# Another order of the query tiles, and of the token tiles finished behind them, in a fused attention kernel on 8 cores

### What does this kernel compute?

```python
h = concatenate([tok(x), txt], axis=1)              # [8, 3264, 64]
h = h + attn(layernorm(h))                          # 8 heads of 8, 4 key heads, rotary, causal
h = h + ffn(layernorm(h))

# attn
scores = einsum('bhqd,bhkd->bhqk', q, k) / sqrt(HD) + causal
out = einsum('bhqk,bhkd->bhqd', softmax(scores), v) ; return out @ Wo.T
# ffn: the 1631 tokens with the largest router weight go through gelu(x w1 + b1) w2 + b2,
# scaled by their weight and added back; the others pass
...
```

### Which lines change?

Query tiles run in the order 0, 1, 2, 4, 6, 5, 3 and token tiles are finished in the order 0, 3, 2, 1, the last of them in `finish`. The heads of each of the other three are loaded as soon as the units that cover it are stored, and VectorE divides them inside the loop of maxima, 6 steps after the first step of the next unit. The side stages start 22 steps before the end and lie 5 or 6 steps apart (before: 20 steps, 3 apart). `FULL_PACE` goes from 1.1 to 1.0. The late loads of term rows go one place ahead in the queue.

```diff
+T_ORDER = (0, 1, 2, 4, 6, 5, 3)
+TILE_ORDER = (0, 3, 2, 1)
...
-FULL_PACE = 1.1
-
-SIDE_STEPS = 20
+FULL_PACE = 1.0
+STEPS_TO_LOAD = 6
+
+SIDE_STEPS = 22
+SIDE_AT = (0, 6, 11, 16, 21)
 LATE_TERMS = 3
+LATE_BEFORE = (0, 1, 2, 3, 4, 5, 6, 7, 8, 9)
...
-        UNITS = [(g, t) for t in range(QT) for g in range(GROUPS)]
+        UNITS = [(g, t) for t in T_ORDER for g in range(GROUPS)]
+        units_before = {m: 1 + max(u for u, (g, t) in enumerate(UNITS)
+                                   if Q_TILES[t][0] < (m + 1) * SPAN_T and sum(Q_TILES[t]) > m * SPAN_T) for m in TILE_ORDER}
...
-        side_from, side_every = len(STEPS) - SIDE_STEPS, 3
-        side_at = {side_from + side_every * n: [(stage, n - stage) for stage in (2, 1, 0) if 0 <= n - stage < CTILES - 1]
-                   for n in range(CTILES + 1)}
+        side_steps = [len(STEPS) - SIDE_STEPS + n for n in SIDE_AT]
+        side_at = {k: [(stage, n - stage) for stage in (2, 1, 0) if 0 <= n - stage < CTILES - 1] for n, k in enumerate(side_steps)}
...
+        transfers += [(place[units_before[m]] + SEND_AFTER + TILE, 2, m) for m in TILE_ORDER[:-1]]
         transfers.sort()
...
-        def maximum_reductions(dve):
+        def maximum_reductions(dve, invert_sums):
...
+            invert_at = {}
+            for i, m in enumerate(TILE_ORDER[:-1]):
+                k = min(len(STEPS) - 1, first_step[units_before[m]] + STEPS_TO_LOAD)
+                done = len(first_order) + sum(len(ops) for spots in slots_at[:k] for ops in spots)
+                invert_at.setdefault(done, []).append((i, m))
             for n, op in enumerate(order):
+                for i, m in invert_at.get(n, ()):
+                    invert_sums(i, m)
...
-                    if 1 <= n <= len(late):
-                        if late[n - 1]:
-                            load_term_rows(sp, split, *late[n - 1], LATE_TERMS)
+                    for item in late[LATE_BEFORE[n]:LATE_BEFORE[n + 1]] if n + 1 < len(LATE_BEFORE) else ():
+                        if item:
+                            load_term_rows(sp, split, *item, LATE_TERMS)
                         else:
                             store_parts(sp, split, CTILES - 1)
                     if kind == 0:
                         maximum_rows(sp, u)
+                    elif kind == 1:
+                        store(u)
                     else:
-                        if u == NU - GROUPS:
-                            for m in range(CTILES - 1):
-                                load_heads(nc, sp, m, NU - GROUPS, heads_out, attn, sums, heads_loaded, o_stored)
-                        store(u)
+                        load_heads(nc, sp, u, units_before[u], heads_out, attn, sums, heads_loaded, o_stored)
...
-                maximum_reductions(dve)
-                for m in range(CTILES - 1):
+                def invert_sums(i, m):
+                    if i == 0:
+                        dve.wait_ge(pads_set, 2)
                     dve.wait_ge(heads_loaded[m], 16 * 2 * HALVES)
                     nc.vector.reciprocal(sums[:, m], sums[:, m]).then_inc(sums_inverted, 1)
-                    dve.wait_ge(sums_inverted, m + 1)
+                    dve.wait_ge(sums_inverted, i + 1)
                     nc.vector.tensor_tensor(attn[:, m], attn[:, m], sums[:, m], ALU.mult).then_inc(attn_ready, 1)
...
+                maximum_reductions(dve, invert_sums)
...
-                load_heads(nc, sp, CTILES - 1, GROUPS * QT, heads_out, attn, sums, heads_loaded, o_stored)
+                load_heads(nc, sp, TILE_ORDER[-1], GROUPS * QT, heads_out, attn, sums, heads_loaded, o_stored)
```

More of the change, by code:

```diff
@@ L978, in maximum_reductions @@
                                         ALU.subtract).then_inc(split_ready, 1)
+            for i, m in invert_at.get(len(order), ()):
+                invert_sums(i, m)
         def copies_by(u):
@@ L1047, in _, with residual, square_centred @@
                     nc.vector.tensor_tensor(attn[:, m], attn[:, m], sums[:, m], ALU.mult).then_inc(attn_ready, 1)
-                def residual(m):
-                    dve.wait_ge(proj_ready, m + 1)
+                maximum_reductions(dve, invert_sums)
+                def residual(i):
+                    m = TILE_ORDER[i]
+                    dve.wait_ge(proj_ready, i + 1)
                     nc.vector.tensor_tensor(h2[:, m], proj_ps, h0[:, m * CT:(m + 1) * CT], ALU.add).then_inc(h2_ready, 1)
-                def square_centred(m):
-                    dve.wait_ge(centred_ready, m + 1)
+                def square_centred(i):
+                    m = TILE_ORDER[i]
+                    dve.wait_ge(centred_ready, i + 1)
@@ L1055, in square_centred, with copy_variance @@
                     nc.vector.tensor_copy(centred[:, m], centred_ps).then_inc(centred_copied, 1)
-                    dve.wait_ge(centred_copied, m + 1)
-                    if m >= 1:
-                        dve.wait_ge(var_ready, m)
+                    dve.wait_ge(centred_copied, i + 1)
+                    if i >= 1:
+                        dve.wait_ge(var_ready, i)
                     nc.vector.tensor_tensor(square, centred[:, m], centred[:, m], ALU.mult).then_inc(squared, 1)
-                def copy_variance(m):
-                    dve.wait_ge(var_ready, m + 1)
-                    nc.vector.tensor_copy(deviation[:, m], var_ps).then_inc(var_copied, 1)
+                def copy_variance(i):
+                    dve.wait_ge(var_ready, i + 1)
+                    nc.vector.tensor_copy(deviation[:, TILE_ORDER[i]], var_ps).then_inc(var_copied, 1)
@@ L1065, in _ @@
                 residual(0)
[L1066 to L1071, removed]
+                for i in range(CTILES - 1):
+                    if i + 1 < CTILES - 1:
+                        residual(i + 1)
+                    square_centred(i)
+                    if i >= 1:
+                        copy_variance(i - 1)
@@ L1236, in outputs, with project, centre @@
                         nc.tensor.sem_inc(o_ready, 1)
-                def project(m):
-                    if m == 0:
+                def project(i):
+                    if i == 0:
                         pe.wait_ge(max_used, len(order))
                     else:
[L1243 to L1251, removed]
+                        pe.wait_ge(h2_ready, i)
+                    pe.wait_ge(attn_ready, i + 1)
+                    nc.tensor.matmul(proj_ps, const("wo"), attn[:, TILE_ORDER[i]], start=True, stop=True).then_inc(proj_ready, 1)
+                def centre(i):
+                    pe.wait_ge(h2_ready, i + 1)
+                    if i >= 1:
+                        pe.wait_ge(centred_copied, i)
+                    nc.tensor.matmul(centred_ps, const("centre"), h2[:, TILE_ORDER[i]], start=True, stop=True).then_inc(centred_ready, 1)
                 def variance(m):
@@ L1385, in finish @@
         ROUNDS = len(DIGITS)
-        STRIPS_OUT = [(m, e) for m in range(CTILES) for e in range(HALVES)]
-        PIECES = [(m, slice(0, HALVES), ROWS) for m in range(CTILES - 1)]
-        PIECES += [(CTILES - 1, slice(0, 1), ROWS), (CTILES - 1, slice(1, 2), TXT // RUN)]
+        STRIPS_OUT = [(m, e) for m in TILE_ORDER for e in range(HALVES)]
+        PIECES = []
+        for i, m in enumerate(TILE_ORDER):
+            PIECES += [(i, slice(0, HALVES), ROWS)] if m < CTILES - 1 else [(i, slice(0, 1), ROWS), (i, slice(1, 2), TXT // RUN)]
         final_ready = [sem(f"final{n}_ready") for n in range(len(PIECES))]
@@ L1392, in finish @@
         piece_of = {}
-        for n, (m, es, rows) in enumerate(PIECES):
+        for n, (i, es, rows) in enumerate(PIECES):
             for e in range(es.start, es.stop):
-                piece_of[m, e] = n
+                piece_of[TILE_ORDER[i], e] = n
         strips_ps = count_ps[:, STRIPS:2 * STRIPS + 1]
@@ L1414, in _, with project, centre_tile @@
             def _(pe):
[L1415 to L1420, removed]
+                def project(i, _):
+                    pe.wait_ge(attn_ready, i + 1)
+                    nc.tensor.matmul(proj_ps[:, 0:CT], const("wo"), attn[:, TILE_ORDER[i]], start=True, stop=True).then_inc(proj_ready, 1)
+                def centre_tile(i, _):
                     pe.wait_ge(h2_ready, 1)
-                    nc.tensor.matmul(centred_ps[:, 0:CT], const("centre"), h2[:, m], start=True, stop=True).then_inc(centred, 1)
+                    nc.tensor.matmul(centred_ps[:, 0:CT], const("centre"), h2[:, TILE_ORDER[i]], start=True, stop=True).then_inc(centred, 1)
                 def variance(m, _):
@@ L1428, in variance, with route @@
                     nc.tensor.matmul(var_ps[:, 0:CT], const("mean"), square, start=True, stop=True).then_inc(var_ready, 1)
-                def route(m, _):
-                    pe.wait_ge(normed_ready, m + 1)
+                def route(i, _):
+                    pe.wait_ge(normed_ready, i + 1)
+                    m = TILE_ORDER[i]
                     for j in range(RUN):
@@ L1437, in route, with first @@
```

(51 more changed lines are left out.)

### What did one profiled run look like?

The page is one execution under the profiler, slowest core; times in us unless marked ns, Lnnn a source line. Parts: engine busy times, 40 slices in busy tenths (PEclk is TensorE's granted clock), DMA queues, the critical chain, the costliest instruction groups (busy, mean ns, idle before and its releaser), DMA issues. The chain is left out here.

```text
span 666.8 us, 13487 instructions; the slowest of 8 cores (660.7 to 666.8 us)
## 1 busy us (share of the span) xinstructions
PE 583.3 (87%) x5455; PEld 209.8 (31%) x5455; DVE 512.1 (77%) x604; ACT 453.0 (68%) x922; POOL 98.7 (15%) x174
## 2 busy tenths in 40 slices
PE   5999985577898989999999999999999999975992
PEld 1222433232332323233332332233333323322551
DVE  0456555899999999999999999999999661207376
ACT  1356242155877878888888888899889888772261
POOL 8003223221210201020010100100100010014001
PEclk9999897589999999999999999999999979995697
DMA  8900423021100000000000000000000020000001
GB/s 250 314 0 4 90 58 68 1 41 30 43 20 15 6 2 4 4 2 5 2 6 1 3 5 2 1 7 1 2 6 2 2 88 2 1 5 21 0 1 50
DMA packets 11709, 19.48 MB, mean 29 GB/s; under 512 B 2824, under 2 KB 9624, under 8 KB 11520
## 3 DMA queue, kind: packets, MB, share of 16 engines
q1 hardware_dynamic: 11216, 17.90, 10.1%
q10 hardware_dynamic: 432, 0.72, 0.4%
HBM read 14.86 MB, written 3.66 MB: 28 GB/s over the span
## 5 line engine op out<-in xcount | busy, mean ns | idle before, releaser
L1156 ACT ACTIVATE probs<-scores 128x512 f32<-128x512 f32 (+5 forms) x784 | 372.5, 538 | 92.1 <-PE scores L1200 82.4
L960 DVE TENSOR_REDUCE part_max<-max_scores 128x2 f32<-128x1024 f32 (+3 forms) x378 | 392.6, 1105 | 14.3 <-PE max_scores L907 10.1
L1227 PE MATMUL out_acc<-probs,v_keys 128*32 128x256 f32 (+3 forms) x2928 | 224.0, 378 | 0.4 <-POOL probs L1108 0.4
L907 PE MATMUL max_scores<-k_rows,q_rows 64*128 64x512 bf16 (+5 forms) x784 | 146.0, 371 | 28.0 <-DVE part_max L960 25.3
L1200 PE MATMUL scores<-q_rows,k_rows 64*128 64x512 bf16 (+5 forms) x784 | 160.8, 357 | 5.7 <-ACT probs L1156 4.6
L1200 PEld LDWEIGHTS scores<-q_rows,k_rows 64*128 64x128 bf16 (+1 forms) x784 | 54.7, 94 | 107.3 <-ACT probs L1156 85.5
L1227 PEld LDWEIGHTS out_acc<-probs,v_keys 128*32 128x32 f32 x2928 | 57.9, 108 | 93.1 <-issue 62.2
L907 PEld LDWEIGHTS max_scores<-k_rows,q_rows 64*128 64x128 bf16 (+1 forms) x784 | 37.6, 94 | 115.7 <-DVE part_max L960 79.4
L1108 POOL TENSOR_SCALAR_AFFINE_SELECT probs<-probs 128x256 f32<-128x256 f32 (+1 forms) x104 | 41.5, 402 | 166.6 <-ACT probs L1156 166.6
L668 DVE TENSOR_TENSOR gated<-gate,image_then_tokens 128x448 f32<-128x448 f32 x36 | 23.8, 706 | 35.5 <-ACT gate L613 31.6
L1085 POOL CAST max_split<-row_max 128x16 bf16<-128x16 f32 x12 | 2.4, 197 | 261.0 <-DVE row_max L924 261.0
(11 more groups left out here) (154 smaller groups left out, 329.3 us busy)
## 6 DMA issues: line engine op xcount, KB each, us to landing
image_then_tokens<-in_x SPq DMA_DIRECT2D x4, 754.0 KB, 15.2
image_then_tokens<-in_x SPq DMA_DIRECT2D x4, 580.0 KB, 13.3
q_rows<-q_parts_dram SPq DMA_DIRECT2D x36, 56.0 KB
consts<-in_constants SPq DMA_DIRECT2D x1, 1792.0 KB, 20.6
q_parts_dram<-q_st SPq DMA_DIRECT2D x7, 168.0 KB, 2.7
k_rows<-k_parts_dram SPq DMA_DIRECT2D x36, 28.0 KB
rotated_then_sums<-heads_dram SPq DMA_DIRECT2D x7, 112.0 KB
normed_then_heads<-heads_dram SPq DMA_DIRECT2D x7, 112.0 KB
```

The source lines that it names most:

```text
L907: last = nc.tensor.matmul(max_scores[to:to + m, n % M_RING, v, 0:keys], q_rows[half(v), g, p, q0:q0 + m], k_rows[half(v), g, k0:k0 + keys] ...
L960: nc.vector.tensor_reduce(part_max[0:m, u % 2, i, :, p, c], max_scores[0:m, n % M_RING, :, 0:keys], AX_X, ALU.max).then_inc(max_used, 1)
L1156: nc.scalar.activation(probs[0:keys, k % P_RING, s, o:width[t]], scores[0:keys, n % S_RING, o:width[t]], ACT.Exp, scale=float(HD) ** -0.5) ...
L1227: last = nc.tensor.matmul(out_acc[VW * s:VW * s + VW, lo:hi], v_keys[0:keys, g, j, v], probs[0:keys, k % P_RING, s, lo:hi], start=(j == 0 ...
```

### What were the times without the change?

| | before |
|---|---|
| median of 3 runs (range) | 669.61 us (667.88 to 670.72) |
| profiled execution | 668.75 us; span of its slowest core 666.8 us |
| spans of the 8 cores | 660.7 to 666.8 us |
| granted TensorE clock, core means | 0.936 to 0.948 |
| TensorE matmul busy | 583.3 us (87%) |
| VectorE busy | 512.1 us (77%) |
| ScalarE busy | 453.0 us (68%) |
| GpSimd busy | 98.7 us (15%) |

### What did the forecast say?

VectorE and ScalarE were taken to limit by turns between token stage and last stage; 10 + 3.6 + 0.7 - 6 - 7 - 2.5, about -1 to -2 us, gave 668 us, between 657 and 678.

### Faster or slower?

Slower: a run takes 1.4% more time than it did.

The changed kernel takes 677.84 us (677.26 to 679.85), the kernel before 668.75 us (665.94 to 670.72) beside it: a ratio of 1.0138, 95% interval 1.0108 to 1.0168. It is slower. The profiled execution's slowest core spans 678.0 us against 666.8; the medians of the eight spans are 673.1 and 664.6.

The account below looks back on a forecast made before the run.

Parts of the forecast that it names:

- two large gains: The starved stretch after about 314 us going, about 6 us, and wider side stages in the tail, about 7 us.
- The large maxima come too early: Tile 6's first unit needs 81.75 steps of maxima when some 56.5 exponential steps can be done: 10 us lost.
- the lag: At tile 6's first unit, exponentials 4 steps behind the old order's about 60.5: 10 us lost.
- The division in the full VectorE stream: Tile 0's division, 2.95 + 0.63 us, moves from the idle tail into the full VectorE stream: 3.6 us more.
- The side stages (projection, addition and normalization of finished token tiles) further apart: In the tail, five steps apart recovers most of the loss: about 7 us gained with the last steps.
- The stretch in which VectorE starves ScalarE is over sooner: After about 314 us, some 75 us at 0.84 against 0.91: about 6 us gained.
- The gentler pace of VectorE's work: A shorter last unit lets VectorE work later at a gentler pace: 2 to 3 us gained.
- A full token tile at the end: The last stage gets a full token tile instead of a part: 0.7 us more.
- the less likely ending: Side stages cost TensorE the same however spaced and the lag stays: 677 us; slower was given 0.31.

### Why was the prediction wrong?

The forecast was a small gain (668 us); the kernel lost 9 us (ratio 1.0138). The two causes are the new tile order and the division put into the loop of maxima. With both undone and the rest kept the kernel took 669.66 us against 669.53 before; with only the division taken out of the loop 673.38 us; with the new order alone 673.57 us. So the order costs about 4 us (ratios 1.0052 and 1.0057 in these two kernels) and the division about 4.5 us more.

The losses were foreseen, one of them too small; of the two large gains set against them one was not there, and the other came from somewhere else:

- **The large maxima come too early: 10 us forecast, 10 to 11 measured, a part of it clock.** From the first row maximum to the end of tile 2 the kernel takes 124.5 us instead of 113.2 (123.5 with the order alone), because VectorE must reduce tile 4's maxima during tile 2's exponentials, not the smaller ones of tile 3. The forecast counted the lag at tile 6's first unit; most of it stands already here, a tile earlier. Between 150 and 190 us VectorE is as good as full in both kernels (39.1 of 40 us before, 36.9 to 39.0 after, by core) and ScalarE falls from 28.7 to between 24 and 26 us of 40. That VectorE is the limit is read from these windows; no run took work from it. TensorE's clock has a part in it, which cores set beside each other show. Where the clock was 1.00 from 150 to 230 us, on core 4 of both kernels, the stretch takes 121.9 us instead of 113.2. Where it fell between 150 and 190 us, it takes 125.1 us after (0.87 or 0.88, four cores) and 116.7 before (0.91, two cores). So the order costs 8.4 to 8.7 us at nearly the same clock, and a fallen clock some 3 us on the cores that it falls on. It falls there in either order: to 0.91 or less on 12 of 40 cores in the profiles of five kernels with the new order, on 3 of 16 in those of two with the old. Issuing the score products of the maxima of tiles 2 and 4 twice kept the clock at 1.00 between 150 and 190 us and cost 6 us more.
- **The division in the full VectorE stream: forecast 3.6 us, measured 5.9 on the slowest core and 5.0 to 5.9 over all.** This term was mis-sized. With the division moved behind the loop the first unit of tile 4 takes 44.3 us, with it inside 50.2 on the slowest core, and the medians of the units behind differ by no more than 0.1. TensorE runs one stream with two maximum buffers: it waited 4.34 us for VectorE, and was then granted half its clock (1.2 GHz) for some 5 us (eight value products in 1.08 us instead of 0.64), in which VectorE in turn lacked work: it was busy 3.85 of 6 us. How the added 2.3 us divide between standstill and clock was not separated. Cut into four quarters, the same division cost 4.0 us, no more than VectorE's own work on it. The Trainium skill, "TensorE: Matmul & The Clock Gate" (Part 1, What's actually happening), says that "the default state is throttled, and activity releases the throttle", at half or full rate; the trace agrees, with a clock of 0.52 over the window behind the standstill and 1.00 where no division stood. No maximum is reduced between 255.5 and 259.0 us, while the division runs. The same page of the Trainium skill (Architectural detail) calls VectorE's queue strictly first in, first out; the trace agrees.
- **The side stages (projection, addition and normalization of finished token tiles) further apart: forecast 7 us with the last steps, measured 0.** This is the step that failed most. In the new order the last two units take 62.0 us with the stages 3 steps apart and 62.1 with 5 or 6, though the wide spacing lifts ScalarE between 550 and 570 us, the very window that the gain was read from, from 14.5 of 20 us to between 17.1 and 17.6. In the old order, with the wide spacing and the other new settings, ScalarE rose there from 14.52 to 16.97 us, and the kernel took the same time (669.66 against 669.53 us). So ScalarE's wait for scores there is not a loss that spacing hides; spacing moves it. The likely reason, not shown by a run of its own, is that TensorE has nine products more to do in its one stream wherever they stand, and is as good as full there (by its modelled busy time 19.8 of 20 us in that window before, 19.9 after).
- **The stretch in which VectorE starves ScalarE is over sooner: forecast 6 us; 6.8 measured, in another place.** Tile 3, now last and for the most part without maxima beside it, takes 62.1 us instead of 68.9. Tile 4, which filled most of the stretch that the gain was read from, gained nothing: 87.5 us before, 88.6 in the new order alone. So this step failed too, and that a gain of its size came is luck.
- **The gentler pace of VectorE's work: forecast 2 to 3 us; 3.0 in the units.** In the new order, tiles 4, 5 and 6 take 3.0 us less with the pace of 1.0 and the earlier late loads than with the old settings. The times of the whole kernels (672.51 and 673.57 us) do not show it clear of noise, and in the old order the same settings gave nothing (ratio 1.0002).
- **A full token tile at the end: forecast 0.7 us, measured about 1 to 2.** Before, on half of the cores the last division started without a wait, on the others after 0.2 to 0.3 us; now it waits 1.0 to 1.7 us on every core for its heads and starts 8.5 to 9.5 us after the last copy of results instead of 7.5 to 8.1. The last stage as a whole varies by 2 us from core to core in either kernel, so the term is not sharper than this.

Put together, by medians of eight cores: +11.3 to the end of tile 2, +5.9 in tile 4, +0.3 in tile 6, -1.2 in tile 5 and -6.8 in tile 3 are +9.5; the attention stretch as a whole, a median of its own, grew by 8.3 us.

The forecast named the ending that came, 677 us if the lag stayed and the side stages cost TensorE the same however they are spaced, and that reason held for the spacing. That its figure was met is in part luck: neither the 2.3 us that the division cost beyond its work nor the gain in tile 3 was foreseen. It was priced as the less likely ending because two gains had been read from shares of windows and not from a wait that the change removes.

### What carries over to other kernels?

When a software pipeline needs the next item's work done ahead of its first step, going to a much larger item puts that work on the path; sum both engines' work up to each item's start before reordering, and trust that sum more than hoped-for savings in the tail. Work slipped into the stream of a full engine costs its own time, and more if another engine waits through it in one stream (here 5.0 to 5.9 us for 3.6); put it behind the last dependent work, or cut it into pieces. An idle share in one window is not yet a gain: spacing out extra products filled ScalarE in that window here and recovered nothing, beside a TensorE that was busy 19.8 of 20 us.

### What did the runs show of the hardware?

A standstill of TensorE of 4.34 us was followed by about 5 us at half clock. Standing still for at most 1.9 us at a time, between quarters of the division, it was still granted 0.86 over 12 us on the slowest core, with no loss beyond VectorE's work: a core at 1.00 took the same time for the unit (48.35 us). The same program meets a fallen clock on some cores and not on others: of the changed kernel's eight, four were granted 0.87 or 0.88 between 150 and 190 us and four 0.99 or 1.00, and the first group took 1 to 3 us longer to the end of tile 2 (125.1 us against 121.9 to 124.0). Units that met no such stretch repeat closely: the first unit of tile 4 without a division took 44.33 to 44.35 us on every core in three different kernels.
